# Three VectorE operations that make a row table, placed at the last look-up instead of behind the first stage

### What does this kernel compute?

```python
# N = 100000 nodes, E = 25000 edges, H = 64, edges sorted by dst
def gnn0(x, src, dst, ea):
    msg_in = concat([x[dst], x[src], ea], axis=1)
    messages = relu(msg_in @ W_m1 + b_m1) @ W_m2 + b_m2
    agg = segment_sum(messages, dst, N)
    updated = relu(concat([x, agg], axis=1) @ W_u1 + b_u1) @ W_u2 + b_u2
    return layer_norm(x + updated, gamma, beta)

def gnn1(x, src, dst):                      # two mean-aggregating layers
    conv = lambda h, Ws, Wn, b: h @ Ws + (segment_sum(h[src], dst, N) * inv_deg) @ Wn + b
    return conv(relu(conv(x, W_self1, W_neigh1, b1)), W_self2, W_neigh2, b2)

x = layernorm(x + gnn0(x, src, dst, edge_attr))
x = layernorm(x + gnn1(x, src, dst))
```

### Which lines change?

The function find_rows is defined ahead of l_place. The place of its call moves: l_place calls it when it has stored the last chunk's look-up (chunk 48, in macro step 17), where it stood behind the loop over stage 1's macro steps. The wait, the three operations and their operands are the same. The reciprocal of the counts stays where it was.

```diff
+            def find_rows():
+                dve.wait_ge(l_found_sb, NCH)
+                after(V.scalar_tensor_tensor(l_row[:, :], l_found[:, :, 0], -float(LH), l_own[:, :], ALU.add, ALU.subtract))
+                after(V.tensor_tensor(l_row[:, :], l_row[:, :], l_found[:, :, 1], ALU.mult))
+                V.tensor_tensor(rows2[:, :], l_row[:, :], l_own[:, :], ALU.add).then_inc(rows_found, 1)
+
             def l_place(c):
                 dve.wait_ge(l_found_ps, count(c))
                 V.tensor_copy(l_found[:, c * TC:(c + 1) * TC, :].rearrange("p t k -> p (t k)"), psE[1][:, 0:2 * TC]).then_inc(l_found_sb, 1)
+                if c == NCH - 1:
+                    find_rows()
...
             for m in range(M1, M2):
                 stage1(m)
-            find_rows()
             dve.wait_ge(counts_in, 16)
             V.reciprocal(counts[:, :], counts[:, :]).then_inc(counts_inv, 1)
```

More of the change, by code:

```diff
@@ L1413, in l_hit_ @@
                 V.tensor_tensor(l_hit[0:LH, c % 2], psE[1][0:LH, :], l_src[0:LH, c % 3], ALU.is_equal).then_inc(l_hit_sb, 1)
-            def l_place(c):
-                dve.wait_ge(l_found_ps, count(c))
-                V.tensor_copy(l_found[:, c * TC:(c + 1) * TC, :].rearrange("p t k -> p (t k)"), psE[1][:, 0:2 * TC]).then_inc(l_found_sb, 1)
             def find_rows():
@@ L1424, in find_rows, with l_place @@
                 V.tensor_tensor(rows2[:, :], l_row[:, :], l_own[:, :], ALU.add).then_inc(rows_found, 1)
+            def l_place(c):
+                dve.wait_ge(l_found_ps, count(c))
+                V.tensor_copy(l_found[:, c * TC:(c + 1) * TC, :].rearrange("p t k -> p (t k)"), psE[1][:, 0:2 * TC]).then_inc(l_found_sb, 1)
+                if c == NCH - 1:
+                    find_rows()
             def q_scan(c):
```

### What does the profiler show before the change?

The page is one execution under the profiler, slowest core; times in us unless marked ns, Lnnn a source line. Parts: engine busy times, 40 slices in busy tenths (PEclk is TensorE's granted clock), DMA queues, the critical chain, the costliest instruction groups (busy, mean ns, idle before and its releaser), DMA issues.

```text
span 1419.5 us, 27328 instructions
## 1 busy us (share of the span) xinstructions
PE 1288.2 (91%) x9226; PEld 1083.0 (76%) x9226; DVE 1074.2 (76%) x2101; ACT 882.8 (62%) x1815; POOL 980.3 (69%) x990
## 2 busy tenths in 40 slices
PE   0599999999999999699999999899999999999930
PEld 0378777787787878489989998688888888888820
DVE  2367777777777777578788887799999998888840
ACT  0266666666666666456666666577777777777720
POOL 1777777777777771177666661777777777777775
PEclk9999999999999999899999999999999999999975
DMA  6234544444445443357777775876777742333210
GB/s 121 59 85 103 121 105 115 100 115 113 100 108 121 100 115 79 91 133 189 192 190 186 183 187 143 185 175 171 178 174 177 180 110 84 101 96 97 90 61 18
DMA packets 299238, 179.36 MB, mean 126 GB/s; under 512 B 234940, under 2 KB 238350, under 8 KB 299048
## 3 DMA queue, kind: packets, MB, share of 16 engines
q1 hardware_dynamic: 265382, 146.37, 40.5%
q0 software_dynamic: 31360, 30.94, 10.6%
q10 hardware_dynamic: 2358, 0.30, 0.1%
HBM read 120.51 MB, written 60.01 MB: 127 GB/s over the span
## 4 chain that ended last, share of the span: by engine, by line
PE 70%; POOL 17%; issue 6%; ACTq 2%; DVE 1%; DMA 1%; POOLq 1%; ACT 1%; SPq 0%; DVEq 0%
POOL out_rows L660 13%; PE psF L697 10%; PE psM L697 9%; PE psE L697 7%; PE psM L690 6%; PE psG L735 4%; PE psG L697 4%; PE psF L711 4%; PE psF L690 3%; POOL er L604 3%; PE psM L765 3%; PE psM L758 3%; PE psM L756 3%; PE psM L766 3%; PE psE L785 3%
## 5 line engine op out<-in xcount | busy, mean ns | idle before, releaser
L604 POOL DMA_INDIRECT er<-in_x,edges x392 | 390.5, 996 | 146.3 <-issue 119.2
L604 POOL DMA_INDIRECT er<-x_rows,rows x196 | 186.7, 953 | 135.0 <-DVE rows L1424 55.8
L604 POOL DMA_INDIRECT er<-h_rows,rows x196 | 198.8, 1014 | 88.2 <-issue 59.4
L660 POOL DMA_INDIRECT out_rows<-held,edges x196 | 203.2, 1036 | 59.8 <-issue 59.2
L1366 DVE TENSOR_TENSOR_SCAN psM<-same,psM 64x512 f32<-64x512 f32 x98 | 124.2, 1268 | 16.5 <-ACT late L960 9.3
L697 PE MATMUL psM<-bd_c,held 128*128 128x128 f32 x784 | 125.0, 275 | 1.0 <-DVE held L1320 1.0
L697 PE MATMUL psF<-bd_u,f_U 128*128 128x128 f32 x640 | 125.0, 277 | 0.8 <-ACT f_U L972 0.8
L697 PE MATMUL psF<-bd_c,f_xT 128*128 128x128 f32 x640 | 124.7, 277 | 0.0
L697 PEld LDWEIGHTS psM<-bd_c,held 128*128 128x128 f32 x784 | 107.1, 192 | 8.7 <-DVE held L1320 5.1
L980 ACT ACTIVATE f_std<-f_var,eps_c 128x8 f32<-128x8 f32 x196 | 58.0, 296 | 86.3 <-DVE f_var L1308 84.7
L697 PEld LDWEIGHTS psF<-bd_u,f_U 128*128 128x128 f32 x640 | 99.3, 193 | 4.6 <-ACT f_U L972 2.6
(11 more groups left out here) (221 smaller groups left out, 3564.6 us busy)
## 6 DMA issues: line engine op xcount, KB each, us to landing
xd<-in_x SPq DMA_DIRECT2D x98, 256.0 KB
out_rows<-g_out SPq DMA_DIRECT2D x98, 256.0 KB
held<-src_line SPq DMA_DIRECT2D x49, 256.0 KB, 3.6
x_rows<-held SPq DMA_DIRECT2D x98, 128.0 KB
same<-same_line SPq DMA_DIRECT2D x98, 128.0 KB
inv<-inv_line SPq DMA_DIRECT2D x98, 128.0 KB
h_rows<-late SPq DMA_DIRECT2D x98, 128.0 KB
same<-same_line SPq DMA_DIRECT2D x49, 130.0 KB
```

Of the source, the lines that this page charges most:

```text
L604: pool.indirect_dma_start(into, None, table, bass.IndirectOffsetOnAxis(index, 0)).then_inc(s, 16)
L660: pool.indirect_dma_start(out, bass.IndirectOffsetOnAxis(edges[:, SIDX, t:t + 1], 0), held[:, t * H:(t + 1) * H], None, bounds_check=bound ...
```

### How fast was the old version?

| what | us |
| --- | --- |
| median of 3 runs (lowest, highest) | 1419.55 (1417.87, 1419.65) |
| the profiled execution: its own time; its span | 1421.52; 1419.5 |
| busy: PE, DVE, POOL, ACT | 1288.2, 1074.2, 980.3, 882.8 |
| DVE find_rows: start of the first operation, end of the third | 593.18, 594.32 |
| PE's first output matmul of stage 2 (q_h_, psE<-bd_s,late) starts | 613.29 |
| PE's first g_hp of stage 2 (psG<-g_xT,bd_s) starts | 606.80 |
| PE's first transposes of the next macro step's f_y start | 617.74 |
| granted PE clock, 580 to 595; 595 to 610; 610 to 625 | 0.89; 0.54; 1.00 |
| PE busy in the same three stretches of 15 us | 10.75; 5.22; 15.00 |
| last PE work; span's end | between 1360 and 1380; 1419.5 |

### Did it help?

The edit hardly moved the run time (-0.29%).

| | before | changed |
| --- | --- | --- |
| median of 12 runs, us | 1419.42 | 1415.23 |
| lowest to highest, us | 1416.35 to 1421.17 | 1412.92 to 1417.71 |
| ratio (95% interval) | | 0.9971 (0.9962 to 0.9979) |
| span of the profiled execution, us | 1419.5 | 1411.9 |
| granted PE clock, mean of the span | 0.975 | 0.977 |

The change is worth 4.2 us (1419.42 - 1415.23), with an interval of 3.0 to 5.4 us. The two profiled spans lie 7.6 us apart, but not all of that is the change: the last look-up, ahead of which the two programs are the same, already stands at 578.14 instead of 579.92.

What follows compares the result with a forecast made beforehand. Bound: the hand-over from stage 1 to stage 2. Gathers start 12 us earlier, means end near 605 (5.2 us earlier), f_y's transposes start 7 us earlier, and this reaches the end: 1412.6 us, range 1409.6 to 1415.6.

Steps and rivals of the forecast that it cites:

- A gain of 7 us: Start of stage 2: TensorE's transposes of f_y start near 610.6 instead of 617.74, 7 us, and the shift reaches the end.
- the last stores to the row table: Stores to x1_rows at the hand-over: should have landed near 582.5, behind the index list, ready near 581.2.
- the next bound: Start of stage 2, count chain: inv for the second chunk lands near 602.4, scan and means end near 605.
- the second load of the inverse counts: Start of stage 2: inv for the second chunk, issued at 599.58 before the change, lands near 602.4.
- it starts about where it did: End of stage 1: the reciprocal, free of the three operations but behind an f_x1 delayed about 1.1 us, does not start earlier.
- its worst case: Count chain alone bounds stage 2, f_x1's 1.1 us travel, early gathers slow last loads: about 1420.6 us; within 0.2% chance 0.07.
- 6.4 us of work from the means to f_y: Start of stage 2, VectorE: this work lets TensorE's transposes of f_y start near 610.6 instead of 617.74.
- the 610.6 of the forecast: Start of stage 2, TensorE: forecast start of the transposes of f_y, instead of 617.74, 7 us earlier.
- a gain at the start of stage 2 reaches the end: Later macro steps: each is full on TensorE and the final scatters have only issue gaps, so the 7 us shift stays.

### Why the prediction had the mechanism and was too hopeful by 2.6 us

The forecast was 1412.6 us with a range of 1409.6 to 1415.6; 1415.23 lies in it, near its upper end. A gain of 7 us was forecast and 4.2 came.

**The main cause.** GpSimd's gathers for stage 2 start earlier, and TensorE no longer stands for them. The gathers started 2.38 us behind the last look-up and not 14.68, and TensorE's waits of 8.10 and 2.70 us went. With the three operations moved as in the change, but GpSimd signalled at the old place, the waits came back (7.05 and 2.68 us) and the kernel took 1419.9 us, 1.0003 of the kernel before. So the time of that signal carries the gain. The prediction said this, and that the last stores to the row table would be the next thing GpSimd waits for; the trace shows that wait.

**Why 12.3 us of earlier gathers give 4.2.** The prediction named the next bound: the chain from the reciprocal of the counts over the stored and reloaded inverse line to VectorE's scans and means. That held. In the changed kernel the first scan waits 4.85 us for the inverse line and TensorE 4.00 us for the means. With the reciprocal alone moved into an idle place of VectorE in stage 1 the kernel before kept its time (ratio 0.9999); with both moved it took 1408.05 us, 10.9 us less than before. The count chain ended 3.7 us before the gathers' chain, so that to shorten the one uncovers the other.

**The count chain was 1.5 us longer than forecast.** The prediction let the second load of the inverse counts land near 602.4 and the means end near 605, 25.1 us behind the last look-up (605 - 579.92) and 5.2 us earlier than before the change. They ended after 26.5 us (604.67 - 578.14), 3.7 us earlier than before (30.2). Of the missing 1.5 us, 0.6 is the reciprocal. The prediction said that it starts about where it did; it starts 14.90 us behind the last look-up and not 14.32. The three operations hold back by 1.2 us f_x1, the dense tile for which TensorE waits (its wait is 2.14 us and was 0.95), and the wide matmuls behind that took 1.91 and 1.51 us where they took 1.58 and 1.12, so that stage 1's end moved by more than the 1.1 us that the operations no longer take in front of the reciprocal. The rest is the load of the inverse line, which took 3.2 us from the end of its issue (599.04) to the second scan (602.21) where 2.2 had been assumed. What made the load longer is open; contention with the early gathers, which the prediction put into its worst case, was not tested alone.

**The step that failed: what bounds the way from the means to the next macro step.** The prediction took VectorE for the bound there, with 6.4 us of work from the means to f_y (a dense tile that VectorE makes and TensorE then transposes, at the start of its next macro step), and left the clock out of account behind TensorE's remaining wait. VectorE took 4.7 us (604.67 to 609.39). TensorE's output matmuls did start when the means were there, but behind 4 us of idle time they ran at the lower clock: 6.24 us and not 3.57. The granted clock was 0.77 between 595 and 610 (1.00 and 0.50 are the two levels, 2.4 and 1.2 GHz). So the transposes of f_y started 6.7 us behind the end of the means (611.33 - 604.67), where the forecast had 5.6 (610.6 - 605): 1.1 us lost. With 4.18 us of matmuls put into the idle time the clock was 1.00, the same way took 4.8 us (606.72, less 601.94 where the means ended) and was then bound by VectorE, and the transposes of f_y came 1.6 us earlier, counted from the last look-up. So of the 2.67 us by which the output matmuls ran over, 1.6 cost time. That kernel took 1411.55 us, a ratio of 0.9945 against 0.9971 for the change alone. The Trainium skill, "TensorE: Matmul & The Clock Gate", Part 1, says that the throttled state is the default and that activity releases it; the trace agrees, with 0.39 us for a piece behind busy time, 0.63 us behind the wait, and 0.39 us again for the last pieces.

**The sum.** 605 and 6.4 us of VectorE make 611.4 and not the 610.6 of the forecast. By its own terms the gain was 6.3 us and the time near 1413.2, so 0.8 us of the gain had no source. At the transposes of f_y the forecast gained 7.1 us (617.74 - 610.6) and the trace shows 4.6; the 2.5 us between them are the 1.5 of the count chain and the 1.1 behind the means, to within rounding. That VectorE's work was set too high and TensorE's too low, and so partly cancelled, is luck.

**The tail.** That a gain at the start of stage 2 reaches the end held: the first gather of stage 3 stands 4.64 us earlier when the different place of the last look-up (1.78 us) is taken off. The last part of the 7.6 us between the two profiled spans, 1.2 us behind that gather, is not explained by any run here and lies within the spread of single executions, 4.8 us for either kernel.

### What carries over to other kernels?

Where a queue stands idle for long at a hand-over, find every chain that ends there, not only the one that ends last. Here moving either chain alone gave 4.2 or 0 us and moving both gave 10.9. Price what stands behind a remaining wait at the clock that the wait leaves: behind TensorE's 4.00 us of idle time its matmuls took 2.67 us more, of which 1.6 us reached the next macro step. With the reciprocal moved too and the wait so removed, the first gather of stage 3 stood 6.3 us earlier, which is more than the wait itself. A small preparation such as a reciprocal that feeds a store and a load can go ahead of the operations behind which it stands, into an idle place; it pays only where its chain is the last to end. (The Trainium skill, "DMA: Bandwidth & Descriptors", Rules for kernel authors, advises for transfers beside computation: issue early and wait late; with both chains early the first scan's wait for the inverse line was 0.38 us instead of 4.85.)

### What was not expected of the hardware?

Adding 18 matmuls whose results nobody reads made the kernel faster, 0.9945 of the kernel before against 0.9971 without them, because TensorE did not fall to the lower clock; the traces show 1.6 us of it. The stretch at the lower clock behind a gap differs between kernels that wait at the same place: in the kernel before, the two wide matmul groups behind the gathered rows took 1.92 and 1.15 us, the clock rising in the second; with only the reciprocal moved they took 1.92 and 1.92, and the granted clock was still 0.92 between 610 and 625. That run's output matmuls started 34.74 us behind the last look-up (615.32 - 580.58) against 33.37 before the change, though the second gathered chunk was used 25.82 us behind it against 25.97. The wait in front of that chunk was 3.83 us there and 2.70 before; whether it or chance prolonged the lower clock no run settles. Either way a place compared between two single traces can move by more than a microsecond through the clock alone.
